# Two transformer layers on one core: other orders of work at the joins of four stages, and class tokens held stationary in the last product

## The edit

Five things are changed, all at these joins and at the start of the last stage.

1. First attention: POOL makes the last image's deviations ahead of the scatter of the image B-3; TensorE's turning of the last rows waits for the rows alone, not for the class row; the eight flips of the bias table are spread between the last steps.
2. The first two fetches of expert outputs stand at the end of the experts' program, not in the next one.
3. Second attention, start: the row tiles go ahead of the class rows on POOL, VectorE, ScalarE and TensorE; five fills are moved from POOL to VectorE.
4. Second attention, end: the last low part of the attention output goes ahead of the last stage's layer norm on VectorE, and on POOL the deviations ahead of the low part of w1.
5. Last stage: in the class tokens' product up, the tokens are the stationary operand and 512 columns of the weights move; the result is copied by ScalarE and turned back by eight transposes; the product stands one chunk earlier. Three ScalarE activations on one column are added: Gelu at the start of the experts, Exp at the start and Gelu at the end of the second attention.

```diff
 # first attention, POOL
+                deviations1(B - 1)
                 scatter(B - 3)
-                deviations1(B - 1)
                 scatter(B - 2)
 # first attention, ScalarE (h: one head of the bias table)
+                for h in range(2):
+                    flipped(h)
                 norm1(B - 1)
                 x1_high(B - 1)
                 class_column(B - 1)
+                logit_halves(B - 1)
                 class_logits(B - 1)
-                logit_halves(B - 1)
+                for h in range(2, 6):
+                    flipped(h)
                 act.wait_ge(s["diff"], 1)
                 nc.scalar.activation(expo[:, :, :, :], expo[:, :, :, :], ACT.Exp).then_inc(s["exp"], 1)
-                for h in range(H1):
-                    act.wait_ge(bias["flip_ps"], h + 1)
-                    nc.scalar.copy(toeplitz[:, h, :], ...)
+                for h in range(6, H1):
+                    flipped(h)
 # first attention, TensorE
                 def turn_x1(b):
-                    pe.wait_ge(s["xn1"], b + 1)
+                    pe.wait_ge(s["xr1"], b + 1)
...
+                flip(0)
+                flip(1)
+                ranks_of(B - 2)
                 turn_x1(B - 1)
                 turn_class(B - 1)
+                logits_of(B - 1)
                 class_logits(B - 1)
-                ranks_of(B - 2)
-                logits_of(B - 1)
+                flip(2)
+                flip(3)
                 ranks_of(B - 1)
+                flip(4)
+                flip(5)
                 pe.wait_ge(s["slot"], 7 * B)
                 class_back(slot_of, bank[5], s["cslot_ps"])
-                for h in range(H1):
+                for h in range(6, H1):
                     flip(h)
 # experts, POOL, at the end
                 per_expert(pool, expert)
+                pool.wait_ge(in_order, 16 * 4 * TPB)
+                for slot in range(2):
+                    pool.wait_ge(y_out[slot], 32 * (E // 2 + 1))
+                for t in range(TPB):
+                    fetch(t)
 # experts, ScalarE, at the start
+                nc.scalar.activation(untold[:, :], ident[:, 0:1], ACT.Gelu)
                 rows_high(0)
 # second attention, POOL (behind the gather of the class rows)
-                for t in range(2 * TPB):
+                for t in range(TPB, 2 * TPB):
                     fetch(t)
-                (five fills and the class deviations)
+                pool.wait_ge(g["minus"], 1)
+                picked(0, minus[:, 0:1])
                 pool.wait_ge(g["nh"], 1)
...
-                deviations(2, 0, TPB)
-                for t in range(2 * TPB, NT):
+                deviations(1, 0, TPB)
+                (the class deviations)
+                for t in range(2 * TPB, 4 * TPB):
                     fetch(t)
+                deviations(3, TPB, 2 * TPB)
                 nc.gpsimd.tensor_tensor(hcb2[:, :], hcls[:, :], bo1[0:B, :], ALU.add).then_inc(g["hcb"], 1)
-                deviations(3, TPB, 2 * TPB)
+                for t in range(4 * TPB, NT):
+                    fetch(t)
 # second attention, VectorE, start
+                (memset nh2, minus)
+                for t in range(TPB):
+                    take(t)
                 (hcls, its statistics)
-                for t in range(TPB):
-                    take(t)
                 dve.wait_ge(g["rstd"], 1)
+                norm2(0, 0)
+                dve.wait_ge(g["rstd"], 2)
                 (xc2)
-                dve.wait_ge(g["rstd"], 2)
-                norm2(0, 0)
+                (memset och, ocl, bias_in)
+                rows_low(0, 0)
                 dve.wait_ge(g["xct"], 2)
                 (low parts of the class rows)
-                rows_low(0, 0)
                 take(TPB)
 # second attention, VectorE, last image
                         if last:
+                            if c == KI - 1:
+                                out_low(b, slot, c)
                             beside_last(c)
...
                 per_image(dve, image)
-                out_low(B - 1, (B - 1) % 2, KI - 1)
                 residual(B - 1)
 # second attention, ScalarE and TensorE, start
+                nc.scalar.activation(unused[:, :], ident[:, 0:1], ACT.Exp)
+                rows_t(0, 0)
                 (high parts of the class rows)
-                rows_t(0, 0)
...
+                turn_rows(0, 0)
                 (turn the class rows)
-                turn_rows(0, 0)
 # second attention, POOL, last image
+                        deviations3(pool, 1)
                         pool.wait_ge(f["w_high"], 2)
                         low_part(nc.gpsimd, w1[:, :, :], up_w[0], up_w[1]).then_inc(f["w_low"], 1)
-                        deviations3(pool, 1)
 # second attention, ScalarE, at the end
                 out_high(B - 1, (B - 1) % 2, KI - 1)
+                nc.scalar.activation(unused[:, :], ident[:, 0:1], ACT.Gelu)
 # last stage
-        CLS_AT = 3
+        CLS_AT = 4
+                def class_rows_out():      # ScalarE, in chunk CLS_AT
+                    for i in range(2):
+                        act.wait_ge(s["hcr_ps"], i + 1)
+                        nc.scalar.copy(hcr[:, F // 2 * i:F // 2 * i + F // 2], bank[2 + i][0:B, :]).then_inc(s["hcr"], 1)
                 def up_cls():              # TensorE, behind up(CLS_AT - 1)
+                    for i in range(2):
+                        cols = slice(F // 2 * i, F // 2 * i + F // 2)
+                        nc.tensor.matmul(bank[2 + i][0:B, :], onesr[:, 0:B], biases[:, cols], start=True, stop=False)
+                        for k in range(KD):
+                            ins = product(bank[2 + i][0:B, :], both((x3ch, x3cl), slice(0, P), k, slice(0, B)),
+                                          both(up_w, slice(0, P), k, cols), False, k == KD - 1)
+                        ins.then_inc(s["hcr_ps"], 1)
+
+                def turn_cls():            # TensorE, behind up(CLS_AT)
                     for m in range(KF):
-                        cols = slice(P * m, P * m + P)
-                        nc.tensor.matmul(bank[5][:, B * m:B * m + B], biases[:, cols], onesr[:, 0:B], start=True, stop=False)
-                        for k in range(KD):
-                            ins = product(bank[5][:, B * m:B * m + B], both(up_w, slice(0, P), k, cols),
-                                          both((x3ch, x3cl), slice(0, P), k, slice(0, B)), False, k == KD - 1)
+                        pe.wait_ge(s["hcr"], m // (KF // 2) + 1)
+                        ins = nc.tensor.transpose(bank[5][:, B * m:B * m + B], hcr[:, P * m:P * m + P], mat("ident", B)[:, 0:B])
                     ins.then_inc(s["hc_ps"], 1)
```

More of the change, by code:

```diff
@@ L622, in vit_tower_kernel @@
         names = ("nh stat0 aggr0 dev0 rstd0 shift0 xn xt_ps xh xl qkv_ps k_step kr q_step qr v vtk_ps vtkm qt_ps qt g_ps gs cls_ps hc out_ps h "
-                 "stat1 aggr1 dev1 rstd1 shift1 xn1 x1t_ps x1h x1l lg_ps lg xct_ps x1c lgc_ps lgc route oh zero counted rank_ps rk "
+                 "stat1 aggr1 dev1 rstd1 shift1 xn1 xr1 x1t_ps x1h x1l lg_ps lg xct_ps x1c lgc_ps lgc route oh zero counted rank_ps rk "
                  "slot idx scattered cslot_ps cidx diff exp back weight cweight_ps").split()
@@ L932, in norm1 @@
                         at = b * TPB + t
-                        nc.scalar.activation(xrow[:, at, :], hrow[:, at, :], ACT.Identity, bias=shift1[:, t:t + 1], scale=rstd1[:, t:t + 1])
+                        ins = nc.scalar.activation(xrow[:, at, :], hrow[:, at, :], ACT.Identity, bias=shift1[:, t:t + 1], scale=rstd1[:, t:t + 1])
+                    ins.then_inc(s["xr1"], 1)
                     nc.scalar.activation(clsrow[0:1, b % 2, 1, :], clsrow[0:1, b % 2, 0, :], ACT.Identity, bias=shift1[0:1, TPB:IMG],
@@ L983, in _, with flipped @@
                         logit_halves(b - 1)
+                def flipped(h):
+                    act.wait_ge(bias["flip_ps"], h + 1)
+                    nc.scalar.copy(toeplitz[:, h, :], bank[4 - 2 * (h % 2)][:, 0:SCOLS]).then_inc(bias["flip_out"], 1)
+                for h in range(2):
+                    flipped(h)
                 norm1(B - 1)
@@ L986, in _ @@
                 class_column(B - 1)
+                logit_halves(B - 1)
                 class_logits(B - 1)
-                logit_halves(B - 1)
+                for h in range(2, 6):
+                    flipped(h)
                 act.wait_ge(s["diff"], 1)
                 nc.scalar.activation(expo[:, :, :, :], expo[:, :, :, :], ACT.Exp).then_inc(s["exp"], 1)
-                for h in range(H1):
-                    act.wait_ge(bias["flip_ps"], h + 1)
-                    nc.scalar.copy(toeplitz[:, h, :], bank[4 - 2 * (h % 2)][:, 0:SCOLS]).then_inc(bias["flip_out"], 1)
+                for h in range(6, H1):
+                    flipped(h)
             @block.tensor
@@ L1083, in turn_class @@
                 def turn_class(b):
+                    pe.wait_ge(s["xn1"], b + 1)
                     pe.wait_ge(s["v"], min(b + 3, B))
```

(57 more changed lines are left out.)

## What the kernel has to compute

```python
h = _L0_tok_ref(x, ...)                                   # 8 x 256 rows of 256
h = concatenate([broadcast(cls_tok), h], axis=1)          # 8 x 257 x 256
h = h + _L0_attn_ref(_layernorm(h), ...)                  # 16 heads, no softmax
h = h + _L0_ffn_ref(_layernorm(h), ...)                   # 8 experts, top 1
h = h + _L1_attn_ref(_layernorm(h), ...)                  # 8 heads, causal, softmax
h = h + _L1_ffn_ref(_layernorm(h), ...)                   # piecewise linear gelu

def _L0_ffn_ref(x, wg, W1, b1, W2, b2):
    top1 = argmax(softmax(xf @ wg)); rank = running count of top1
    slot = where(rank < capacity, top1 * capacity + rank, trash)
    buf[slot] = xf                                        # scatter
    y = gelu(buf @ W1 + b1) @ W2 + b2                     # for each expert
    return y[slot] * weight                               # gather

def _L1_ffn_ref(x, w1, b1, w2, b2):                       # 256 -> 1024 -> 256
    h = round8(x @ w1 + b1)
    h = round8(interp(h, 33 knots of exact gelu))
    return round8(h @ w2 + b2)
```

## Where the time went without the edit

| what | value |
|---|---|
| time, median of 3 runs | 744.09 us (741.6 to 746.65) |
| profiled execution | its own time 748.16 us, its span 746.4 us |
| TensorE matmul, weight load | 627.0 us (84%), 512.5 us (69%) |
| VectorE, ScalarE, POOL | 485.0 us (65%), 321.2 us (43%), 186.0 us (25%) |
| mean granted TensorE clock | 0.913 of full |

### One profiled run, no edit

How to read it: one execution, slowest core, us unless ns; L and a number is a source line. 1 busy time by engine, 2 the same in 40 slices (tenths; PEclk the granted TensorE clock), 3 DMA queues, 4 the chain that set the end, 5 groups by cost and what they waited for, 6 DMA issues and landing times. The chain is left out here.

```text
span 746.4 us, 11804 instructions
## 1 busy us (share of the span) xinstructions
PE 627.0 (84%) x3848; PEld 512.5 (69%) x3848; DVE 485.0 (65%) x1434; ACT 321.2 (43%) x737; POOL 186.0 (25%) x180
## 2 busy tenths in 40 slices
PE   1745899999558999999538779999999859999997
PEld 1403667776438989999426557788777649888785
DVE  4574676776324455556537957777677745999786
ACT  0321344334125444555205335555555615666563
POOL 2443122123121464654284030000010122000000
PEclk9855899999668999999859989999999977999999
DMA  8006700000029544554221000000000000000001
GB/s 282 0 0 233 226 1 9 22 14 23 22 63 285 168 149 150 156 175 149 93 69 46 1 1 2 1 0 0 0 0 0 1 1 1 0 1 29 29 2 56
DMA packets 33377, 45.95 MB, mean 62 GB/s; under 512 B 3858, under 2 KB 26756, under 8 KB 33208
## 3 DMA queue, kind: packets, MB, share of 16 engines
q1 hardware_dynamic: 31736, 41.23, 17.9%
q0 software_dynamic: 1600, 4.21, 1.8%
HBM read 33.80 MB, written 9.50 MB: 58 GB/s over the span
## 5 line engine op out<-in xcount | busy, mean ns | idle before, releaser
L1809 ACT ACTIVATE prob<-sx,low 128x129 f32<-128x129 f32 (+1 forms) x128 | 56.8, 446 | 49.8 <-DVE low L1637 49.8
L1637 DVE CUSTOM_DVE_ANT_0 sx<-bank,toeplitz 128x129 f32<-128x129 f32 (+1 forms) x128 | 38.3, 356 | 27.6 <-issue 18.9
L1331 ACT ACTIVATE hraw<-kvbank,b1t 128x324 f32<-128x324 f32 x64 | 34.0, 532 | 50.4 <-PE kvbank L227 44.0
L225 PE MATMUL vkbank<-w2h,htl 128*108 128x256 f32 x192 | 54.3, 283 | 0.0
L227 PE MATMUL vkbank<-w2h,hth 128*108 128x256 f32 x192 | 53.8, 280 | 0.0
L226 PE MATMUL vkbank<-w2l,hth 128*108 128x256 f32 x192 | 53.8, 280 | 0.0
L220 POOL TENSOR_TENSOR w1l<-w,w1h 128x2048 fp32r<-128x2048 f32 x7 | 32.3, 4611 | 73.1 <-ACT w1h L217 73.1
L225 PE MATMUL kvbank<-xeh,w1l 128*128 128x324 f32 x128 | 42.8, 334 | 4.8 <-POOL w1l L220 2.6
L2199 ACT ACTIVATE hq<-kvbank,shift 128x512 f32<-128x512 f32 x32 | 21.9, 686 | 50.4 <-PE kvbank L227 50.4
L217 DVE CAST hth<-hraw 128x324 fp32r<-128x324 f32 x64 | 33.7, 536 | 13.9 <-ACT hraw L1331 13.6
L227 PE MATMUL kvbank<-xeh,w1h 128*128 128x324 f32 x128 | 40.4, 316 | 0.0
(11 more groups left out here) (452 smaller groups left out, 1952.3 us busy)
## 6 DMA issues: line engine op xcount, KB each, us to landing
w<-in_L_ffn_W SPq DMA_DIRECT2D x16, 1024.0 KB, 8.1
xe<-expert_in SPq DMA_DIRECT2D x8, 324.0 KB
expert_in<-zrow SPq DMA_DIRECT2D x10, 256.0 KB
xrow<-in_x SPq DMA_DIRECT2D x2, 1024.0 KB, 7.4
xrow<-hrow SPq DMA_DIRECT2D x4, 512.0 KB
w<-in_L_ffn_w SPq DMA_DIRECT2D x2, 1024.0 KB, 8.8
out<-xrow SPq DMA_DIRECT2D x8, 256.0 KB
expert_out<-ys SPq DMA_DIRECT2D x8, 216.0 KB
```

The source lines that it names most:

```text
L225: nc.tensor.matmul(to, wl, xh, start=start, stop=False)
L1331: nc.scalar.activation(hraw[:, m % RING, :], kvbank[:, m % 2, 0:MT * MR], ACT.Gelu, bias=b1t[:, bass.ds(e * KF + m, 1)]).then_inc(s["gelu" ...
L1637: ins = nc.vector.tensor_tensor_reduce(sx[i][:, at:at + n], bank[1 + i][:, at:at + n], toeplitz[:, h, at:at + n], -0.125, 3e38, ALU.add, A ...
L1809: ins = nc.scalar.activation(prob[:, h, at:at + n], sx[i][:, at:at + n], ACT.Exp, bias=low[:, i, t:t + 1], scale=-1.0, accum_out=total[slo ...
```

## Measured

New time over old: 0.9853, so faster.

| | median | lowest to highest |
|---|---|---|
| before | 744.1 us (4 runs) | 741.6 to 746.65 |
| changed | 732.9 us (4 runs) | 730.71 to 734.62 |

The ratio is 0.9853, with a 95% interval of 0.9813 to 0.9892: 11.2 us less, between about 8 and 14. The profiled execution of the changed kernel took 734.19 us, its span is 732.4 us.

A forecast was written before the change was run, and what follows sets the result against it. Stage joins were taken to decide, short POOL, VectorE and ScalarE chains holding TensorE idle; the last stage was TensorE-bound. 4.5 + 2.5 + 3.5 + 6 = 16.5 us off 744.1 gave 727.6, predicted as 728 us, range 719 to 737.

The forecast's parts named there:

- the four places: First attention into experts 4.5 us, experts into second attention 2.5, into the last stage 3.5, class product there 6.
- Two terms of the sum: Experts into second attention, 2.5 us saved, and the last stage's class product, 6 us saved.
- the rows starting 4.5 us sooner: First attention into experts: normalised rows start near 194.4 instead of 198.92 us, with deviations ahead of POOL's scatter; 4.5 us counted.
- the flips' copies: First attention's end: the bias copies, spread into gaps, no longer trail; no separate saving counted.
- the join of the second attention and the last stage: TensorE waits 4.83 us for the last low part, which VectorE reaches only after other work; 3.5 us saved.
- The class tokens' product: Last stage: wide matmuls replace the product running from 620.25 to 630.03; 4.5 to 6 us saved, counted as 6.
- its own upper bounds: Last stage's class product: fourteen matmuls of 512 columns take at most 5.5 us, eight turns under 1.
- The step of the forecast that failed here: Last stage, class product to its turning back: eight turns under 1 us, no term for waiting on ScalarE's copy.
- The join of experts and second attention: Some 3 of 4.3 us between aggregates and normalised rows go; with early fetches, later class rows and table load, 2.5 saved.
- The rival named for the other side: Early fetches delay the program's end equally and TensorE awaits VectorE's first outputs: no faster, near 742 us; within 1% 0.10.

## Afterwards

### Why the kernel is faster, and by less than forecast

The forecast was 728 us, 16.5 off, in a range of 719 to 737. The kernel took 732.9, 11.2 off. The side and the mechanism at two of the four places were right. Two terms of the sum, 8.5 us together, gave 0.6. By stretches between fixed events, the four places give 5.6, -0.3, 3.0 and 0.9 us, 9.2 in all; the measured 11.2 us holds that within its interval of 8 to 14, and the 2.0 us between them are tied to no step. That the forecast came as near as 5.3 us is in part luck.

The main cause is the order of POOL's work at the end of the first attention, ahead of the experts. The last image's deviations (variance, negative mean, power, shift) no longer wait behind the scatter of an earlier image; the normalised rows start 2.0 us behind their aggregate instead of 6.4, and everything up to the experts' first product hangs on these rows. That one line moved alone in the kernel before took the time from 742.41 to 737.97 us, ratio 0.9931 [0.9891, 0.997]. With the whole of this join's old order put back in the changed kernel it took 737.02 us instead of 732.9. The forecast had the rows starting 4.5 us sooner and counted just that. By the stretch between fixed events the whole join is worth 5.6 us: 4.1 are that line, and 1.5 come from the rest, the earlier turning of the rows and the spread flips. The forecast named the flips' copies alone and counted nothing for them.

At the join of the second attention and the last stage 3.5 us were forecast, since TensorE waited 4.83 us for a low part that VectorE reached late. The wait is 1.25 us now. With the old order of VectorE and POOL there put back alone, the stretch and all that follows it were 3.0 us longer in the trace, while the time, 733.22 us, could not tell it from the changed kernel. Of eight profiles, the five with the new order have TensorE's output product 1.6 us behind its last turn, the three with the old one 4.4 to 5.1.

The class tokens' product was forecast at 6 us and gave 0.9. That the product itself would shrink was right: 3.2 us instead of 9.8. (By its own upper bounds, 5.5 us for the products and 1 for the turns, the saving would have started at 3.3 us and not at 4.5.) In the kernel before, the narrow products had come 0.11 us apart at a granted clock of 1.00 (2.4 GHz), and 0.21 apart once it had fallen to 0.50 (1.2 GHz) in the midst of them, although the profile counts TensorE as busy throughout (9.78 of 9.78 us, at a mean of 0.62). The Trainium skill, "TensorE: Matmul & The Clock Gate", section "LDWEIGHTS (loading the stationary operand)", says that a weight load's time goes by the number of its columns, P / 1.2 ns, which is 107 ns for 128 columns; the 0.11 us of this trace agree, the 0.21 us at the lower level do not, and the weight loads were busy all 9.78 us of that stretch.

The step of the forecast that failed here is the new hand-over between the product and its turning back, which the sum put at nothing. ScalarE copies the result, and its copy stood behind two Gelu steps of chunk 3, themselves behind the rounding of chunk 4, for which ScalarE waited on TensorE. TensorE then waited 3.05 us for the copy, its clock fell behind that wait, and the next products took 0.63 us instead of 0.39. With the copy alone moved ahead of chunk 4's rounding the wait was gone, the clock stayed at 1.00, the stretch was 17.33 us instead of 22.85 (23.74 before), and the kernel took 724.85 us, ratio 0.973 [0.9677, 0.9784]; of these 8.0 us less, 5.5 lie in this stretch and the rest where nothing was moved. So 23.74 - 17.33 = 6.4 us were there to be had, as the forecast had it; one place in a list gave 5.5 of them back. With the old product put back the time was 730.38 us, no slower than the changed kernel.

The join of experts and second attention was forecast at 2.5 us and gave none: from the last store to TensorE's first product 20.95 us, 20.60 before. The forecast was that of the 4.3 us between the first rows' aggregate and the normalised rows some 3 would go, less what early fetches cost by holding POOL at the program's end; that cost it under-priced. All engines wait for each other at the end, and with the fetches the wait behind the store was 5.1 us instead of 0.2. POOL then had the class rows and two more fetches ahead of the deviations, and 3.4 of the 4.3 us remained. Without the early fetches alone they were 1.3 us, so the 3 us did go; the stretch was 19.05 us and the time 730.63 us, with an interval that overlaps the changed kernel's. By the traces the rest of the changes at this join is thus worth 1.6 us, and the fetches cost 1.9. In the same stretch three fills moved to VectorE stand ahead of the low part that TensorE needs, and its wait for this part is 2.55 us instead of 1.49. That the fills make the 1.1 us more is argued from the order of the steps; no run moved them.

The rival named for the other side, early fetches that delay the end and a TensorE that then waits for VectorE's first outputs, came true in its first half. In its second half TensorE did wait, but for ScalarE, not VectorE: with the copy moved, TensorE went through at full clock and VectorE's outputs were there.

What stays open: the second attention's stretch is 4.2 us shorter, of which the last join is 3.0, and the experts' stretch 1.4. The remaining 1.2 us are less than the 2.2 us by which that stretch differs among the five kernels with the new order (213.2 to 215.4 us). The experts' stretch took 138.1 to 140.0 us in the six kernels with the function table loaded ahead, and 139.05 us in the kernel before with POOL's one line moved, which loads it within the stretch. So neither can be put down to the tables or told from the spread.

### What to carry to other kernels

At a join of stages look for the step that all wait for and ask what stands ahead of it in its own engine's list; moving one line past unrelated work was worth more here than a faster product. When a cheaper operation brings a new hand-over to another engine, place that step in a gap of that engine's list before counting the gain, since a wait of TensorE can cost clock behind it too: here one of 3.05 us was followed by 6.2 us at a mean granted clock of 0.54. And work begun early at the end of a program is not free if the program's end waits for it, nor early if it needs the same last store as the end does.

### What the runs showed of the hardware that was not expected

A program's end waited for POOL's gathers beyond their issue. SyncE's wait for the last store ended about 362.2 us and its wait at the program's end some 5.1 us later, near 367.3; POOL's last gather was issued from 364.48 to 365.43. From the start of that issue it is 2.8 us, the DMA view's median from issue to landing for such a gather, so the end seems to have waited for the landing; no run tried it by itself. In the three kernels without such gathers the wait at the end was 0.2 us.

TensorE's granted clock fell to its lower level while fifty-six products of 8 columns ran back to back with no idle time in the profile (1.00 from 620.25 to 622.51 us and 0.50 from 622.64 to 629.90 in the kernel before), and behind a wait of 3.05 us in the changed one; with neither, the same stretch ran at 1.00.
